# Two of six row-transform points computed with four half-width column products, and the fine half of each operand made by an accumulating DMA

### Which function is being tuned?

```python
def _gn(v, G=32, eps=1e-5):
    B_, C_, H_, W_ = v.shape
    g = v.reshape(B_, G, C_ // G, H_, W_)
    m = jnp.mean(g, axis=(2, 3, 4), keepdims=True)
    s = jnp.var(g, axis=(2, 3, 4), keepdims=True)
    return ((g - m) / jnp.sqrt(s + eps)).reshape(v.shape)
...
# x: (32, 256, 64, 64) float32, weight: (256, 256, 3, 3) float32
x_hat = jnp.fft.rfftn(x, s=(LL, LL), axes=(-2, -1))
w_hat = jnp.fft.rfftn(weight[:, :, ::-1, ::-1], s=(LL, LL), axes=(-2, -1))
res = jnp.einsum('bihw,oihw->bohw', x_hat, w_hat)
out = jnp.fft.irfftn(res, s=(LL, LL), axes=(-2, -1))[:, :, pad:, pad:]
...
x = x + _L0_conv_ref(_gn(x), L0_conv_weight)
```

### Which lines change?

Points 1 to 4 keep their products. For the end points 0 and 5 the three column taps are no longer three full-width products (64 columns of each row): pairs of neighbouring output columns come from four products of half the width. Two of them use the differences of input columns at distance two, with the first tap and with minus the third; two use the sum and the difference of the two middle columns, with half the sum and half the difference of taps. The two middle products ("inner") are computed first; ScalarE keeps a copy of each in SBUF, crossed and signed; then the two outer products ("outer") are accumulated in PSUM onto what stands there, and VectorE adds bank and copy. Both end points have own weight tiles `ue_hi`, `ue_lo` and one bank for each block of output channels.

The fine half is made without VectorE: ScalarE writes minus the coarse half into `v_lo` (and the coarse half into `v_hi`, a second pass), and a DMA issued by GpSimd adds the float32 item onto `v_lo`. This is done for four items a unit (two pairs, two end points), in two float32 item buffers in turn. The order of the work on every engine is rewritten; `xn` and `diff` are laid out by channel block, `diff` with a zero column on each side; the first image runs a schedule of its own (`late`), in which the statistics and first transforms of image 1 come after image 0's products.

```diff
+    A, B, E0, E5 = range(4)
+    PAIR_BANKS = (((0, 1), (2, 3)), ((4, 5), (0, 1)))
+    END_BANKS = ((2, 3), (4, 5))
+    N_U = 10
...
+        item = sb("item", [P, 2, CT * 2 * W], f32)
+        v_hi = sb("v_hi", [P, 4, CT * 2 * W], f16)
+        v_lo = sb("v_lo", [P, 4, CT * 2 * W], f16)
+        u_hi = sb("u_hi", [P, 4, UCOL], f16)
+        u_lo = sb("u_lo", [P, 4, UCOL], f16)
+        ue_hi = sb("ue_hi", [P, 2, 4, TAP], f16)
+        ue_lo = sb("ue_lo", [P, 2, 4, TAP], f16)
...
+            for n in range(8 * IMAGES):
+                pool.wait_ge(nhi_ready, n + 1)
+                pool.dma_start(v_lo[:, item_kind(n), :], item[:, n % 2, :],
+                               accum_op=ALU.add).then_inc(lo_added[item_kind(n)], 16)
...
+            def minus_high(u, k):
+                n = 4 * u + k
+                free = (pair_done, 4 * u + 2 * k - 2) if k < E0 else (end_done, 4 * u)
+                wait_all(act, (rows_ready, n + 1), free)
+                nc.scalar.activation(v_lo[:, k, :], item[:, k % 2, :], ACT.Copy,
+                                     scale=-1.0).then_inc(nhi_ready, 1)
+            def high(u, k):
+                nc.scalar.activation(v_hi[:, k, :], item[:, k % 2, :], ACT.Copy).then_inc(hi_ready, 1)
...
+            def keep_inner(u, c, summed=0):
+                b0 = END_BANKS[c][0]
+                m = prod[:, b0:b0 + 2, :].rearrange("p j (s n) -> p j s n", s=2)
+                f = kept(c)[:, :, :].rearrange("p j (s n) -> p j s n", s=2)
+                wait_all(act, (inner_done, 2 * u + c + 1), (sums_ready, summed),
+                         (pair_read, 4 * u + 3) if c == 0 else (x_done, 2 * u))
+                nc.scalar.activation(f[:, :, 0, :], m[:, :, 1, :], ACT.Copy, scale=unsc[:, 2, c:c + 1])
+                nc.scalar.activation(f[:, :, 1, :], m[:, :, 0, :], ACT.Copy,
+                                     scale=unsc[:, 0, c:c + 1]).then_inc(inner_kept, 1)
+            def unit(i, par, h, last=False, late=False):
+                u = 2 * i + h
+                stats = not last and not late
+                ahead = not (last and h == 1)
+                behind = late and h == 1
+                if h == 0 and stats:
+                    add_up(i + 1, 1 - par, 0, 0, 2 * u)
+                copy_first(u, A, 0)
+                minus_high(u, E0)
+                if h == 1 and stats:
+                    root_up(i + 1)
+                high(u, E0)
+                if h == 0 and stats:
+                    add_up(i + 1, 1 - par, 0, 1, 2 * u)
+                if behind:
+                    square_up(i + 1, 1 - par, 0)
+                minus_high(u, E5)
+                copy_first(u, A, 1)
+                if h == 1 and stats:
+                    norm_edges(i + 1, 0)
+                    norm_rows(i + 1, 1 - par, 0, 0)
+                high(u, E5)
+                if h == 1 and stats:
+                    norm_rows(i + 1, 1 - par, 0, 1)
+                if h == 0 and stats:
+                    add_up(i + 1, 1 - par, 1, 0, 2 * u)
+                if behind:
+                    square_up(i + 1, 1 - par, 1)
+                copy_first(u, B, 0)
+                if ahead and not behind:
+                    minus_high(u + 1, A)
+                    high(u + 1, A)
+                if h == 0 and stats:
+                    add_up(i + 1, 1 - par, 1, 1, 2 * u)
+                copy_first(u, B, 1)
+                keep_inner(u, 0)
+                if behind:
+                    root_up(i + 1)
+                if ahead and not behind:
+                    minus_high(u + 1, B)
+                keep_inner(u, 1, 4 * (i + 2) if h == 0 and stats else 0)
+                if ahead and not behind:
+                    high(u + 1, B)
+                if behind:
+                    normalise(i + 1, 1 - par, 0)
+                    minus_high(u + 1, A)
+                    high(u + 1, A)
+                    minus_high(u + 1, B)
+                    high(u + 1, B)
+                if h == 0 and late:
+                    for hh in range(2):
+                        for c in range(CH):
+                            add_up(i + 1, 1 - par, hh, c, 2 * u + 2)
+                if h == 0 and stats:
+                    square_up(i + 1, 1 - par, 0)
+                    square_up(i + 1, 1 - par, 1)
+                if h == 1 and not last:
+                    normalise(i + 1, 1 - par, 1)
...
+            act.wait_ge(u_ready, N_U)
+            image(0, 0, late=True)
...
+            def pair(u, k, c, first_unit=False):
+                if first_unit and c == 0:
+                    pe.wait_ge(u_ready, 2 * k + 2)
+                if c == 0:
+                    wait_all(pe, (hi_ready, 4 * u + k + 1), (lo_added[k], 16 * u + 16))
+                if k == A:
+                    free = (pair_read, 4 * u) if c == 0 else (end_read, 2 * u - 1)
+                else:
+                    free = (end_read, 2 * u) if c == 0 else (pair_read, 4 * u + 1)
+                wait_all(pe, free)
...
+            def end_terms(l, c, q, half, opens, closes):
+                hi, lo = (v[:, E0 + l, :].rearrange("p (q c n) -> p q c n", q=4, c=CH) for v in (v_hi, v_lo))
+                bank = prod[:, END_BANKS[c][l], half * NCOL:(half + 1) * NCOL]
+                n = 0
+                for ci in range(CH):
+                    col = ci * C + c * P
+                    for w, v in ((ue_hi, hi), (ue_hi, lo), (ue_lo, hi)):
+                        ins = nc.tensor.matmul(bank, w[:, l, q, col:col + P], v[:, q, ci, :],
+                                               start=(opens and n == 0),
+                                               stop=(closes and n == 3 * CH - 1), skip_group_check=True)
+                        n += 1
+                return ins
+            def inner(u, first_unit=False):
+                if first_unit:
+                    pe.wait_ge(u_ready, N_U)
+                for c in range(CH):
+                    wait_all(pe, (pair_read, 4 * u + 2 + c))
+                    for l in range(2):
+                        if c == 0:
+                            wait_all(pe, (hi_ready, 4 * u + E0 + l + 1), (lo_added[E0 + l], 16 * u + 16))
+                        end_terms(l, c, 2, 0, True, False)
+                        ins = end_terms(l, c, 3, 1, False, False)
+                    ins.then_inc(inner_done, 1)
+            def outer(u):
+                for c in range(CH):
+                    pe.wait_ge(inner_kept, 2 * u + c + 1)
+                    for l in range(2):
+                        end_terms(l, c, 0, 0, False, True)
+                        ins = end_terms(l, c, 1, 1, False, True)
+                        ins.then_inc(end_done, 1)
...
+            def unit(i, h, last=False, late=False):
+                u = 2 * i + h
+                first_unit = late and h == 0
+                stats = not last and not late
+                pair(u, A, 0, first_unit)
+                if h == 1 and stats:
+                    group_var(i + 1)
+                if h == 1 and late:
+                    group_mean(i + 1)
+                pair(u, A, 1)
+                pair(u, B, 0, first_unit)
+                pair(u, B, 1)
+                if h == 1 and late:
+                    group_var(i + 1)
+                inner(u, first_unit)
+                if h == 0 and stats:
+                    group_mean(i + 1)
+                outer(u)
...
+            def set_free(u, k):
+                n, before = 4 * u + k, (k + 2) % 4
+                wait_all(dve, (hi_ready, n - 1), (lo_added[before], 16 * u if k < E0 else 16 * u + 16))
+            def rows_a(u):
+                set_free(u, A)
+                wait_all(dve, (norm_ready, u + 1))
+                v = item[:, A % 2, :].rearrange("p (c t m) -> p c t m", c=CH, t=TILES)
+                for c in range(CH):
+                    tiles = xn[:, c, 1:1 + HALF, :].rearrange("p (t r) w -> p t (r w)", r=4)
+                    lower, upper = tiles[:, :, 0:2 * W], tiles[:, :, 2 * W:4 * W]
+                    ins = nc.vector.scalar_tensor_tensor(v[:, c], lower, -4.0, upper, ALU.mult, ALU.add)
+                ins.then_inc(pq_ready, 1)
+                pq = item[:, A % 2, :].rearrange("p (n j w) -> p n j w", j=2, w=W)
+                dve.wait_ge(pq_ready, u + 1)
+                nc.vector.tensor_tensor(pq[:, :, 0, :], pq[:, :, 1, :], pq[:, :, 0, :],
+                                        ALU.add).then_inc(sum_ready, 1)
+                dve.wait_ge(sum_ready, u + 1)
+                nc.vector.scalar_tensor_tensor(pq[:, :, 1, :], pq[:, :, 1, :], 2.0, pq[:, :, 0, :], ALU.mult,
+                                               ALU.subtract).then_inc(rows_ready, 1)
+            def rows_b(u):
+                wait_all(dve, (rows_ready, 4 * u), (norm_ready, u + 1))
+                flat = diff[:, :, :, :, :].rearrange("p c t r w -> p c (t r) w")
+                nc.vector.tensor_tensor(flat[:, :, :, 1:W + 1], xn[:, :, 2:HALF + 2, :], xn[:, :, 0:HALF, :],
```

(148 more changed lines are left out.)

293 lines of the change are left out of this document (105 added, 188 removed).

### Where does the old version spend its time?

The page is one execution under the profiler, slowest core; times in us unless marked ns, Lnnn a source line. Parts: engine busy times, 40 slices in busy tenths (PEclk is TensorE's granted clock), DMA queues, the critical chain, the costliest instruction groups (busy, mean ns, idle before and its releaser), DMA issues.

```text
span 3054.3 us, 35859 instructions
## 1 busy us (share of the span) xinstructions
PE 3005.8 (98%) x13988; PEld 1374.1 (45%) x13988; DVE 2475.6 (81%) x2081; ACT 1394.3 (46%) x1160; POOL 1.7 (0%) x10
## 2 busy tenths in 40 slices
PE   4999999999999999999999999999999999999999
PEld 2444444444444444444444444444444444444444
DVE  8878878788887788787888877887878878778876
ACT  5454444544444544445444445444454444554441
POOL 0000000000000000000000000000000000000000
PEclk7999999999999999999999999999999999999999
DMA  3122122122121221222222212212122122122111
GB/s 139 71 97 110 69 96 99 65 110 100 65 110 69 96 110 69 96 84 80 110 84 80 110 64 101 110 64 101 74 91 110 73 92 108 57 110 108 57 55 55
DMA packets 37168, 271.02 MB, mean 89 GB/s; under 512 B 4128, under 2 KB 4128, under 8 KB 4128
## 3 DMA queue, kind: packets, MB, share of 16 engines
q1 hardware_dynamic: 37152, 270.81, 23.0%
HBM read 136.58 MB, written 134.22 MB: 89 GB/s over the span
## 4 chain that ended last, share of the span: by engine, by line
PE 98%; DVE 1%; ACT 1%; DMA 0%; issue 0%; DVEq 0%; SPq 0%
PE prod L333 98%; ACT junk L212 0%; DMA xbuf<-in_L_conv_weight_dram 0%; ACT xn L234 0%; PE stat L342 0%; PE stat L347 0%; DVE xbuf L536 0%; DVE wmax L521 0%; DVE w_row L549 0%; PE prod L369 0%; DVE v_lo L463 0%; DVE diff L436 0%; ACT v_hi L245 0%; DVE sumdiff L549 0%; DVE u_lo L541 0%; DVE xbuf L553 0%
## 5 line engine op out<-in xcount | busy, mean ns | idle before, releaser
L333 PE MATMUL prod<-v_hi,u_hi 128*128 128x504 f16 (+1 forms) x4608 | 1750.4, 380 | 17.7 <-DVE v_lo L463 17.7
L333 PE MATMUL prod<-v_hi,u_lo 128*128 128x504 f16 (+1 forms) x4608 | 1750.4, 380 | 0.0
L333 PE MATMUL prod<-v_lo,u_hi 128*128 128x504 f16 (+1 forms) x4608 | 1750.4, 380 | 0.0
L333 PEld LDWEIGHTS prod<-v_hi,u_hi 128*128 128x128 f16 x4608 | 456.3, 99 | 555.8 <-issue 18.9
L245 ACT ACTIVATE v_hi<-vrow 128x2048 f16<-128x2048 f32 x192 | 366.3, 1908 | 735.7 <-DVE vrow L452 536.5
L333 PEld LDWEIGHTS prod<-v_hi,u_lo 128*128 128x128 f16 x4608 | 451.1, 98 | 545.6 <-issue 1.4
L333 PEld LDWEIGHTS prod<-v_lo,u_hi 128*128 128x128 f16 x4608 | 451.1, 98 | 538.0 <-issue 1.1
L480 DVE SCALAR_TENSOR_TENSOR sumdiff<-prod,unsc,first 128x512 f32<-128x512 f32 x256 | 191.7, 749 | 492.1 <-ACT first L260 276.3
L463 DVE TENSOR_TENSOR v_lo<-vrow,v_hi 128x2048 f16<-128x2048 f32 x192 | 439.1, 2287 | 41.7 <-ACT v_hi L245 41.7
L258 ACT ACTIVATE first<-prod,unsc 128x512 f32<-128x512 f32 x256 | 174.7, 682 | 645.8 <-PE prod L333 645.8
L487 DVE TENSOR_TENSOR xbuf<-xbuf,sumdiff 128x2048 f32<-128x2048 f32 x128 | 293.3, 2292 | 4.4
(11 more groups left out here) (56 smaller groups left out, 629.3 us busy)
## 6 DMA issues: line engine op xcount, KB each, us to landing
xbuf<-in_x_dram SPq DMA_DIRECT2D x128, 1024.0 KB, 6.4
out_dram<-xbuf SPq DMA_DIRECT2D x128, 1024.0 KB, 3.9
xbuf<-in_L_conv_weight_dram SPq DMA_DIRECT2D x2, 1152.0 KB, 6.3
```

Source lines behind the costliest of these rows:

```text
L333: ins = nc.tensor.matmul(bank[:, :, o0:o1], u[:, j, col:col + P], v[:, k, :, b, ci, o0 + kw - 1:o1 + kw - 1], start=(n == 0), stop=(n == 3 ...
```

### How fast was the old version?

| | before |
|---|---|
| time, median of 3 runs | 3055.5 us (3055.39 to 3055.66) |
| span of the profiled execution | 3054.3 us |
| TensorE matmul busy | 3005.8 us (98%), 13988 instructions |
| TensorE weight load busy | 1374.1 us (45%), overlaps the matmuls |
| VectorE busy | 2475.6 us (81%), 2081 instructions |
| ScalarE busy | 1394.3 us (46%), 1160 instructions |
| GpSimd busy | 1.7 us |
| DMA | 271.02 MB, mean 89 GB/s; 23.0% of the 16 engines' span |
| chain that ended last | TensorE 98%, VectorE 1%, ScalarE 1% |

### What did the forecast say?

The prediction took TensorE to bound the kernel and summed 2680 (products) + 60 (lost between units) + 50 (before the first product) + 25 (image 0's late schedule) + 15 (tail) = 2830 us, range 2750 to 2950.

### What happened to the run time?

The edit saved 8.9% of the run time.

The changed kernel takes 2783.0 us (2782.6 to 2783.6) against 3055.6 us (each the median of four runs): a ratio of 0.9107, 95% interval 0.9094 to 0.9120, 8.9% faster. Its profiled execution spans 2781.1 us.

What follows compares the result with a forecast made beforehand.

Steps and rivals of the forecast that it cites:

- The DMA risk: 256 accumulating DMAs, no row pricing them: over 11.5 us each fills the old time, 12.5 us gives about 3300 us; slower 0.10.
- products of 64 units: TensorE's matmuls: 31.1 us full-width plus 10.8 us half-width make 41.9 us a unit, 2680 us for 64.
- lost between the units: Steady part: engines working in order, one image of statistics between, lose 1 to 3 us an image, about 60 us.
- before the first product: Start of the kernel, before TensorE's first product: 50 us stay.
- exposed by the first image's own schedule: First image: image 0's late schedule exposes about 25 us.
- tail: End of the kernel: the longer tail adds about 15 us.

### Why was the prediction right, and which terms were not?

The forecast was 2830 us (range 2750 to 2950); measured were 2783.0 us, ratio 0.9107 (0.9094 to 0.9120).

**Main cause, as forecast: fewer streamed columns on TensorE.** TensorE was the engine that set the end of the old kernel. The change turns the 72 full-width products of the two end points of a unit (a half image) into 96 of 256 columns. The forecast priced a half-width product at 0.112 us and a unit at 41.9 us. The trace shows 10.48 us for 96, 0.109 us each, and 83.70 us an image instead of 93.63 us. With the columns put back by 48 extra half-width products a unit, and all else as changed, the kernel took 3113.4 us, and an image grew by 10.48 us, the price of the added 96 products to the hundredth. That shows the cause with the number: 330 us between the two. The gain over the old kernel is less, 273 us, as everything else in the change costs 58 us: with the old number of columns it is that much slower than the old kernel.

The Trainium skill, page "TensorE: Matmul & The Clock Gate", section "Back-to-back issue gap", gives N / 2.4 + 2.5 ns for the isolated gap of one matmul at full clock, 109.2 ns for N = 256; by that rule, the trace agrees (109 ns at granted clock 1.00). The same section gives about 131 ns for N = 512 in a sustained stream; here a sustained stream of 504 and 512 columns took 216 ns, and the measurement decides.

**The weight load stayed hidden.** The forecast noted that a load of 0.10 us barely fits beside a product of half width. In the changed kernel the load's records last 99 ns and the products start every 109 ns. It fits.

**VectorE's relief is a condition, and no gain by itself.** The forecast put VectorE at about 39 us a unit, 94% of it. The trace shows 39.0 us of busy time (2497.6 / 64), 90% of the whole span; in a steady unit of 41.85 us it is occupied for 38.4 us. With the fine halves subtracted on VectorE again the kernel took 3340.2 us: VectorE needs 47.8 us of busy time a unit and the units take about 51 us. So without the DMA the column products lose more than they bring. Put alone into the old kernel, the DMA made it slower: 3152.6 us with one row buffer, 3099.1 us with two, though VectorE's busy share fell from 81% to 66%, because VectorE had not been the limit there. Neither part gives the gain alone; the time itself is TensorE's.

**The DMA risk did not come true.** The strongest way to the other side was that an accumulating DMA took over 11.5 us of all 16 engines. Its median time to landing is 5.8 us, and all 256 take 36% of the engines' span, 3.9 us of all engines each (0.36 x 2781 / 256). The bound of 11.5 us itself was too generous: it left out that the loads and stores of x already filled 23.0% of the engines' span, some 700 us of 3054.3 us. With these in the sum, an estimate of the bound is about 9 us. The Trainium skill, page "DMA: Bandwidth & Descriptors", section "Anatomy of one DMA — SWDGE (gpsimd) path", fits a DMA issued by GpSimd at 2.0 us plus its bytes at 436 GB/s, an estimate of 4.4 us for the 1 MB of float32 read here. The trace shows 5.8 us as the median and up to 11.7 us, and these decide.

**The terms that were mis-sized.** The forecast was a sum of five terms. Against the span of 2781.1 us, the trace gives for each:

| term | forecast | measured |
|---|---|---|
| products of 64 units | 2680 | 2662 (64 x 41.60) |
| lost between the units | 60 | 17 (2596.0 - 31 x 83.20) |
| before the first product | 50 | 54 |
| exposed by the first image's own schedule | 25 | 38 (121.6 - 83.2) |
| tail | 15 | 9 |

The largest miss is the second term. The forecast charged 1 to 3 us an image, because VectorE, ScalarE and TensorE depend on each other in order. Measured: 83.74 us an image on average, against 83.20 us of products, and nearly all of the 0.5 us between them is statistics matmuls (0.12 + 0.22 + 0.12 us in the chain of an image). These 43 us are most of the distance between forecast and time. The first image went the other way: TensorE's last stop before image 1 alone is 20.0 us, and the term came out 13 us larger than forecast. So the forecast lies as near as it does partly because its errors offset each other: some 66 us too much in three terms, some 17 us too little in two.

It was not that there was ample room between the units: the copy that the last outer products wait for ends 1.2 us before they start. With 2.3 us more VectorE work a unit the kernel took 2904.6 us, 1.9 us lost a unit, though VectorE stood idle 3.5 us a unit (83.7 - 76.8 us, halved) in the changed kernel. With the same work and ScalarE's late copy moved ahead it took 2924.0 us: another wait took over, 91.6 us in all against 102.1 us before, and after it TensorE ran at a lower granted clock (0.54 in a stretch of 3.7 us), so that its busy time rose by 34 us. The mechanism of the forecast exists; the changed kernel stands just short of it.

### What carries over to other kernels?

Here TensorE was the whole chain, and saved columns paid their exact price in the steady part, because every other engine's list still fitted the shorter period. Price both the columns and those lists, because the shorter period turns engines that were idle 19% of the time into limits. Moving work off an engine that did not end the chain brought nothing by itself here and cost a new hold on a buffer, but it was the condition for the other saving. Measure slack where the work would go, by adding a known piece there: idle time on the page counts only if it lies on the right side of the waits. And price the first image by its own products: they too became cheaper, so a first image that is 25 us longer than before (121.6 against 96.5 us) hides 38 us in which TensorE does not get on.

### What was not expected of the hardware?

- An accumulating DMA of 2048 float32 onto 2048 f16 for each of 128 partitions landed in 5.7 us at the fastest, and the median was 5.8 us in the changed kernel. The slowest, of the same size, took 11.7 us there and 14.0 us in the old kernel with the DMA alone. The median hides two groups. Of the 256 in the changed kernel 135 landed within 6.5 us, and none of these had a load or store of x under way beside it for more than 0.5 us; the other 121 took 9.8 us on average, and 119 of them had x traffic beside them for at least 1.7 us. No run moved the two kinds of transfer apart, so that the x traffic is what slows them is likely and not shown.
- With the added work and the copy moved ahead, after TensorE had stood for 3.1 us, its matmuls started every 0.43 us instead of 0.216 us for some 3.5 us, at a granted clock of 0.54 for the stretch, that is about the 1.2 GHz level. So one wait an image of 2.7 us cost about 1.7 us more. In the run with the added work alone TensorE's waits were shorter (1.6 us on average, two an image) and its busy time was 34 us less for the same matmuls.
